# Local attention: where a tile's second scores stand among its packs of transposed probabilities and their value products

## The chip, the core and the metric

The program runs on one core of one Trainium2 chip. A core has five engines with a queue of their own each, which run in program order and wait for one another by semaphores: TensorE (PE, matrix products; PEld is its weight load), VectorE (DVE), ScalarE (ACT), GpSimd (POOL) and SyncE (SP, which here issues transfers). The metric is the time of one execution on the device in microseconds (us).

## The reference

The kernel computes a block with two modulated branches: a global attention with a second, geometric attention, and then two layers of local attention and gated feed-forward. The change is in the local attention, which for each of the two layers is

```python
h = shift_token(x)                       # second half of the channels from the token before
q, k, v = split(h @ wqkv)                # 8 heads of 64
q, k = rotary_xpos(l2norm(q) * qs, l2norm(k) * ksc)
# windows of 128 tokens; a window looks at its own keys and those of the window before
sim = einsum('bhwid,bhwjd->bhwij', bq * 8, bk)
sim = where((i < j) | (i > j + 128) | (j == -1), -max, sim)
attn = softmax(sim)
out = einsum('bhwij,bhwjd->bhwid', attn, bv)
x = x + out @ wo                         # the feed-forward follows
```

There are 2 x 2048 tokens of 256 channels, so 32 windows of 128 tokens, and two layers. Everything is float32.

## The kernel before

A tile is one window of 128 tokens; a layer has tiles 0 to 31, and each engine's part of the phase is a function `tile(t, p, more, first)` that is called for one tile after the other (p is t's parity; tiles 2 to 27 run in a loop of two tiles). `more` is 3 for tiles 0 to 28 and 2, 1, 0 for the last three. The order of the work on an engine is the order in which this function is written; there is no scheduler. The engines' tiles overlap: while tile t is in its softmax, PE already makes the products of t + 1 and t + 2 and transposes the input of t + 3.

PE's tile (L1522) before the change, in its order: the first scores (heads 0 to 3, `scores(t, p, 0)`, L1473: a product with the mask and four with the keys for two heads at a time); the last two value products of tile t - 1 (`weigh`, L1502); the queries of t + 2 (`make_queries`, L1451); the output projection of t - 1 (`project`, L1513); the second scores (heads 4 to 7); packs 0 and 1 (`transpose_probs`, L1489: a pack is the four 128 x 128 transposes of two heads' probabilities into one bank of `pt_ps`); the values of t + 1 (`make_values`, L1456); the transposed input of t + 3 (`make_later_input`, L1432); the first two value products of t; keys and queries of t + 1 transposed (L1465, L1469); the keys of t + 2 (`make_keys`, L1444); packs 2 and 3.

ACT's tile (L1615): squares for the norms of t + 1, the output copy of t - 1, the exponentials of packs 0 and 1, the copy of the values, the copy of pack 0 to SBUF (`copy_probs`, L1605), the exponentials of pack 2, the copy of pack 1, the first part of the input of t + 3 (`make_input`, L1571), the exponentials of pack 3, the copies of the transposed keys and queries, and the copies of packs 2 and 3.

DVE's tile (L1714): the maximum of the first scores (`maxima`, L1692), the norms of t + 1, the normalising of pairs 0 and 1 (`normalise`, L1701), the residual of t - 1, the maximum of the second scores, the keys of t + 1 scaled, the rotation of the queries of t + 2, the normalising of pair 2, the low part of the input of t + 3 (`make_low_input`, L1655), the normalising of pair 3, the rotation of the keys of t + 2. POOL's tile (L1782) has the inverse norms and two additions (L1774 for the queries, L1769 for the keys).

What ties the engines together around the change:

- A pack x waits for DVE's normalised pair x (`pn_done`, L1490), its copy on ACT for the pack (`pt_ready`, L1606), the value product x for the copy (`pt_done`, L1506).
- The second scores overwrite the bank of the first and wait for the exponentials of packs 0 and 1 (`p_done`, L1475); DVE's second maximum waits for the scores (`s_ready`, L1693), the exponentials of packs 2 and 3 for the maximum (`top_done`, L1598).
- The transposed input of t + 3 and the keys of t + 2 use the same bank, `in_ps[:, 1, :]`. ACT copies the input from it and DVE reads it for the low part; the keys wait until DVE has done so (`ht_low`, L1446).
- POOL's addition of the queries of t + 2 waits until those of t + 1 have been transposed (`q_tr`, L1773).

Of the kernel before, what the change touches and what calls it, by code (L numbers as in the profile page):

```python
# [1347 lines left out]
def local_attention_phase(nc, S, W, io, layer, stage):  # L1348

    with ExitStack() as ctx:  # L1350
# [41 lines left out]
        with nc.Block() as block:  # L1392
# [32 lines left out]
            def _(pe):  # L1425
# [47 lines left out]
                def scores(t, p, half):  # L1473

                    pe.wait_ge(q["p_done"], 4 * at(t) + 2 * half + P0 + START)  # L1475
                    mask = mask_odd[:, :, :] if p else mask_even[:, ds(t // 2 % (NT // 2), 1), :]
                    for a in range(2):
                        pe.matmul(s_ps[:, a, :].rearrange("p (x n) -> p x n", x=2), S.ident_bf[:, :], mask.to_broadcast([P, 2, 2 * P]), start=True, stop=False)
                    if half == 0:
                        pe.wait_ge(q["q_t_done"], at(t) + 1 + START)  # L1480
                        pe.wait_ge(q["k_t_done"], at(t) + 1 + START)
                    for x in range(2):
                        for a in range(2):
                            rows = slice(a * LD, (a + 1) * LD)
                            last = pe.matmul(s_ps[:, a, x * 2 * P:(x + 1) * 2 * P], q_t[rows, 2 * half + x, :],  # L1485
                                             k_t[rows, 2 * half + x, :, :].rearrange("p s n -> p (s n)"), start=False, stop=x == 1)
                    last.then_inc(q["s_ready"], 1)

                def transpose_probs(t, x, more):  # L1489
                    pe.wait_ge(q["pn_done"], 4 * at(t) + x + 1 + START)  # L1490
                    if x < 2:
                        pe.wait_ge(q["pt_done"], 4 * at(t) + x - 2 + 1 + START)
                    elif more:
                        pe.wait_ge(q[("k_t_done", "q_t_done")[x - 2]], at(t) + 2 + START)
                    else:
                        pe.wait_ge(q["pt_done"], 4 * at(t) + x - 2 + 1 + START)
                    for a in range(2):
                        for s in range(2):
                            last = pe.transpose(pt_ps[:, x % 2, (2 * a + s) * P:(2 * a + s + 1) * P], probs[:, 2 * x + a, s * P:(s + 1) * P], S.ident[:, :])  # L1499
                    last.then_inc(q["pt_ready"], 1)  # L1500
# [21 lines left out]
                def tile(t, p, more, first=True):  # L1522
                    begins = first and t == 0
                    scores(t, p, 0)
                    if not begins:
                        weigh(t - 1, 2)
                        weigh(t - 1, 3)
                    if more >= 2:
                        make_queries(t + 2, p)
                    if not begins:  # L1530
                        project(t - 1, more)
                    scores(t, p, 1)
                    transpose_probs(t, 0, more)
                    transpose_probs(t, 1, more)
                    if more:
                        make_values(t + 1, 1 - p)
                    if more == 3:
                        make_later_input(t + 3, 1 - p, not begins)
                    weigh(t, 0)
                    weigh(t, 1)  # L1540
                    if more:
                        transpose_keys(t + 1)
                        transpose_queries(t + 1)
                    if more >= 2:
                        make_keys(t + 2, p, more - 1)
                    transpose_probs(t, 2, more)
                    transpose_probs(t, 3, more)
# [21 lines left out]
            @block.scalar  # L1569
            def _(act):  # L1570
                def make_input(u, p, reused=True):  # L1571
                    act.wait_ge(q["ht_ready"], at(u) + 1 + START)
                    if reused:
                        act.wait_ge(q["v_ready"], at(u) - 1 + START)
                    act.activation(ht[:, p, 0, :, :].rearrange("p k n -> p (k n)"), in_ps[:, 1, 0:CC * P], ACT.Copy).then_inc(q["ht_done"], 1)

                def make_squares(u):

                    act.wait_ge(q["rot_q"], at(u) + 1 + START)
                    act.wait_ge(q["rot_k"], at(u) + 1 + START)  # L1580
                    act.wait_ge(q["norm_done"], at(u) + START)
                    act.activation(sq[:, :, :].rearrange("p h d -> p (h d)"), in_ps[:, 0:2, :].rearrange("p a n -> p (a n)"), ACT.Square).then_inc(q["sq_done"], 1)  # L1582

                def make_values(u, p):
                    act.wait_ge(q["v_ready"], at(u) + 1 + START)
                    act.wait_ge(q["pv_done"], 4 * at(u) + P0 + START)
                    act.activation(v[:, p, :], in_ps[:, 2, :], ACT.Copy).then_inc(q["v_done"], 1)

                def make_keys(u, p):
                    act.wait_ge(q["k_tr"], at(u) + 1 + START)  # L1590
                    act.activation(k_t[:, :, p, :], pt_ps[:, 0, :].rearrange("p (x n) -> p x n", x=PAIRS), ACT.Copy).then_inc(q["k_t_done"], 1)

                def make_queries(u):
                    act.wait_ge(q["q_tr"], at(u) + 1 + START)
                    act.activation(q_t[:, :, :], pt_ps[:, 1, :].rearrange("p (x n) -> p x n", x=PAIRS), ACT.Copy).then_inc(q["q_t_done"], 1)  # L1595

                def exponentials(t, p, x):
                    act.wait_ge(q["top_done"], 2 * at(t) + x // 2 + 1 + START)  # L1598
                    for a in range(2):
                        hd = 2 * x + a  # L1600
                        last = act.activation(probs[:, hd, :], s_ps[:, a, x % 2 * 2 * P:(x % 2 + 1) * 2 * P], ACT.Exp,  # L1601
                                              bias=bias[:, hd:hd + 1], scale=inv[:, p, hd:hd + 1], accum_out=den[:, hd:hd + 1])
                    last.then_inc(q["p_done"], 1)

                def copy_probs(t, x):  # L1605
                    act.wait_ge(q["pt_ready"], 4 * at(t) + x + 1 + START)  # L1606
                    act.wait_ge(q["pv_done"], 4 * at(t) + x - 1 + P0 + START)
                    act.activation(pt[:, x % 2, :, :].rearrange("p s n -> p (s n)"), pt_ps[:, x % 2, :], ACT.Copy).then_inc(q["pt_done"], 1)  # L1608

                def copy_output(t):  # L1610
                    act.wait_ge(q["pv_done"], 4 * at(t) + 4 + P0 + START)
                    act.wait_ge(q["y_ready"], at(t) + START)
                    act.activation(o_t[:, :, :].rearrange("p x n -> p (x n)"), o_ps[:, :], ACT.Copy).then_inc(q["o_done"], 1)

                def tile(t, p, more, first=True):  # L1615
                    begins = first and t == 0
                    if more:
                        make_squares(t + 1)
                    if not begins:
                        copy_output(t - 1)  # L1620
                    exponentials(t, p, 0)
                    exponentials(t, p, 1)
                    if not begins:
                        make_values(t, p)
                    copy_probs(t, 0)
                    exponentials(t, p, 2)
                    copy_probs(t, 1)
                    if more == 3:
                        make_input(t + 3, 1 - p)
                    exponentials(t, p, 3)  # L1630
                    if more:
                        make_keys(t + 1, 1 - p)
                        make_queries(t + 1)
                    copy_probs(t, 2)
                    copy_probs(t, 3)

                make_input(0, 0, False)
                make_input(1, 1, False)
                if stage:
                    stage.normalise(act, GROUPS - 2, 0)  # L1640
                    stage.normalise(act, GROUPS - 1, 1)
                make_squares(0)
                act.wait_ge(q["setup"], 2 * (layer + 1) + START)
                make_values(0, 0)
                make_input(2, 0)
                make_keys(0, 0)
                make_queries(0)

                W.load_up(act, S, io, layer)
                tiles(act, tile)  # L1650
                copy_output(LAST)

# [524 lines left out]
```

## Time and profile before

| | us |
|---|---|
| median of 3 runs (2698.32 to 2711.17) | 2700.52 |
| the profiled execution | 2706.18 |
| its span, first to last instruction | 2704.5 |
| PE busy | 2493.1 (92%) |
| DVE busy | 2169.6 (80%) |
| ACT busy | 1582.9 (59%) |
| POOL busy | 570.9 (21%) |
| mean granted clock of TensorE, share of full speed | 0.955 |

The shares are averages over stages with different limits. The two local attention phases lie at about 1250 to 1746 us and 1975 to 2465 us of the span, each followed by a feed-forward. A matmul's end in the profile is modelled, so that durations of neighbours overlap; what a group of products costs PE is read from the distance between the starts of one group and the next (the pitch). An idle time in brackets at a row's end is followed by what ended it.

### The profile page before, as it was taken

Reading aid. Unit: us, or ns where it says so; the run is one execution under the profiler, and the core shown is the slowest. Engines: PE = TensorE matmul, PEld = TensorE weight load, DVE = VectorE, ACT = ScalarE, POOL = GpSimd, SP = SyncE. Lnnn points to the kernel's source line nnn. Section 1 sums busy time; section 2 is a strip of 40 time slices with the busy share of each in tenths; the row PEclk is TensorE's granted clock in tenths of the full one; section 3 lists DMA queues with packets and bytes.
Section 4 is the critical chain, followed back from the end, with each engine's and each line's share of the span. In section 5 each row is a group of like instructions: output and inputs, shape, how many; then the busy total and the mean of one; then the engine's idle time right before and its main releaser. Section 6 shows DMA issues by size and latency. Waiting matters only on the chain. (4 is left out here: it accounts for less than half of the span.)

```text
span 2704.5 us, 44774 instructions
## 1 busy us (share of the span) xinstructions
PE 2493.1 (92%) x13944; PEld 1528.7 (57%) x13944; DVE 2169.6 (80%) x4533; ACT 1582.9 (59%) x3493; POOL 570.9 (21%) x411
## 2 busy tenths in 40 slices
PE   6777999999999999997999999799989999997998
PEld 3333333333333333345777777588767777775777
DVE  5888999999999999977888888555558888884665
ACT  3543676666666766653666666544346666664342
POOL 2211011101010110116433333100033333331000
PEclk8786999999999999998999999899989999998999
DMA  3344354555544544454000000220020000001111
GB/s 130 121 127 129 99 135 115 135 130 129 127 111 111 133 120 120 110 196 142 17 18 16 20 17 18 76 75 22 1 63 10 8 10 8 10 18 42 58 58 40
DMA packets 124229, 204.41 MB, mean 76 GB/s; under 512 B 22224, under 2 KB 71440, under 8 KB 120768
## 3 DMA queue, kind: packets, MB, share of 16 engines
q1 hardware_dynamic: 111344, 169.86, 22.7%
q0 software_dynamic: 8688, 21.27, 2.8%
q10 hardware_dynamic: 4080, 11.86, 1.2%
q8 instruction: 57, 0.93, 0.2%
q14 instruction: 60, 0.49, 0.1%
HBM read 124.91 MB, written 54.13 MB: 66 GB/s over the span
## 5 line engine op out<-in xcount | busy, mean ns | idle before, releaser
L1101 ACT ACTIVATE probs<-st_ps 128x512 f32<-128x512 f32 (+3 forms) x640 | 338.9, 530 | 303.4 <-PE st_ps L1030 165.8
L1154 DVE SCALAR_TENSOR_TENSOR geo_x<-geo_rows,kp_t 128x512 f32<-128x512 f32 (+3 forms) x640 | 439.8, 711 | 3.7 <-ACT probs L1103 3.7
L1133 DVE TENSOR_REDUCE chunk_max<-a_ps 128x1 f32<-128x512 f32 (+3 forms) x640 | 359.0, 603 | 40.6 <-PE a_ps L1013 35.0
L1103 ACT ACTIVATE probs<-geo_x 128x512 f32<-128x512 f32 (+3 forms) x640 | 360.6, 563 | 14.2 <-DVE geo_x L1160 13.8
L1441 PE MATMUL local_in_ps<-w_local,local_ht 128*128 128x512 f32 x1152 | 321.8, 416 | 9.7 <-ACT local_sq L1582 5.5
L1601 ACT ACTIVATE local_probs<-local_s_ps,local_bias,local_inv 128x256 f32<-128x256 f32 x512 | 283.8, 567 | 15.8 <-DVE local_bias L1699 15.8
L1045 PE MATMUL o_ps<-probs,vx_first 128*33 128x512 f32 (+3 forms) x1280 | 275.3, 552 | 0.0
L1898 PE MATMUL ff_ag_ps<-ff_ht_parts,w 128*128 128x512 f32 (+1 forms) x1056 | 257.1, 402 | 17.5 <-DVE ff_gate L2007 9.2
L1045 PE MATMUL o_ps<-probs,vx_ 128*33 128x512 f32 (+3 forms) x1280 | 270.6, 545 | 0.0
L1608 ACT ACTIVATE local_pt<-local_pt_ps 128x512 f32<-128x512 f32 x256 | 145.8, 595 | 210.8 <-PE local_pt_ps L1499 210.8
L1695 DVE TENSOR_REDUCE local_top<-local_s_ps 128x4 f32<-128x1024 f32 x128 | 156.8, 1225 | 116.3 <-PE local_s_ps L1485 116.3
L1441 PEld LDWEIGHTS local_in_ps<-w_local,local_ht 128*128 128x128 f32 x1152 | 207.2, 193 | 58.0 <-issue 19.0
L1898 PEld LDWEIGHTS ff_ag_ps<-ff_ht_parts,w 128*128 128x128 f32 (+1 forms) x1056 | 198.1, 190 | 71.5 <-DVE ff_gate L2007 17.2
L1706 DVE TENSOR_SCALAR local_probs<-local_probs,local_rden 128x256 f32<-128x256 f32 x512 | 222.4, 477 | 9.0
L1780 POOL TENSOR_TENSOR local_inv<-local_norm,half 128x16 f32<-128x16 f32 x64 | 186.5, 2913 | 168.4 <-DVE local_norm L1684 102.2
L1911 PE MATMUL ff_y_ps<-ff_w,ff_act_t 128*128 128x256 f32 x1152 | 149.5, 285 | 14.5 <-DVE ff_act_t L2013 13.9
L1509 PE MATMUL local_o_ps<-local_pt,local_v_ring 128*64 128x128 f32 x2048 | 154.4, 282 | 5.0 <-ACT local_pt L1608 4.0
L1911 PEld LDWEIGHTS ff_y_ps<-ff_w,ff_act_t 128*128 128x128 f32 x1152 | 140.5, 190 | 21.2 <-DVE ff_act_t L2013 21.0
L1013 PE MATMUL a_ps<-k_first,q_first 96*128 96x512 f32 (+2 forms) x320 | 122.3, 458 | 30.7 <-DVE chunk_max L1133 14.9
L1774 POOL TENSOR_TENSOR local_qk_nat<-local_rot_c,local_rot_s 128x512 f32<-128x512 f32 x64 | 84.7, 1323 | 299.1 <-PE local_pt_ps L1462 298.0
L1485 PE MATMUL local_s_ps<-local_k_t,local_q_t 64*128 64x256 f32 x1024 | 146.1, 404 | 0.6 <-ACT local_q_t L1595 0.6
L1949 ACT ACTIVATE ff_gate<-ff_ag_ps,b 128x512 f32<-128x512 f32 x96 | 66.0, 687 | 132.4 <-PE ff_ag_ps L1898 83.9
(199 smaller groups left out, 4209.5 us busy)
## 6 DMA issues: line engine op xcount, KB each, us to landing
geo_rows<-geo SPq DMA_DIRECT2D x64, 512.0 KB, 7.7
piece_lo<-in_pieces POOLq DMA_DIRECT2D x15, 768.0 KB, 5.8
weight_parts<-piece_hi SPq DMA_DIRECT2D x15, 768.0 KB, 3.4
weight_parts<-piece_lo SPq DMA_DIRECT2D x15, 768.0 KB, 6.0
raw<-out_t SPq DMA_DIRECT2D x128, 64.0 KB
shares_in<-shares SPq DMA_DIRECT2D x64, 128.0 KB, 5.0
q_first<-q_parts SPq DMA_DIRECT2D x24, 256.0 KB, 4.1
k_first<-k_parts SPq DMA_DIRECT2D x24, 256.0 KB, 6.4
```

The source lines that it names most:

```text
L1045: ins = pe.matmul(o_ps[kind * HALF:kind * HALF + VW, g % 2, off:GTOK], vx[s][:, j, :], probs[:, i % PSLOTS, kind, off:GTOK], start=j == 0, ...
L1101: act.activation(probs[:, s % PSLOTS, 0, off:GTOK], st_ps[:, (b * NB + s) % STBANKS, off:GTOK], ACT.Exp).then_inc(q["st_used"], 1)
L1103: act.activation(probs[:, s % PSLOTS, 1, off:GTOK], geo_x[:, s % GSLOTS, off:GTOK], ACT.Exp).then_inc(q["probs_ready"], 1)
L1133: dve.reduce_max(chunk_max[:, it, c:c + 1], a_ps[:, n % ABANKS, 0:width], AX.X).then_inc(q["a_used"], 1)
L1154: ins = dve.scalar_tensor_tensor(out[:, off:GTOK], geo[:, 1, at], kp_t[:, j, ds(b, 1)].rearrange("p o -> p o"), geo[:, 0, at], ALU.add, AL ...
L1441: last = pe.matmul(in_ps[:, j, :], ht[:, p, a, k, :], w[:, b, k, j * INNER:(j + 1) * INNER], start=i == 0, stop=i == len(steps) - 1)
L1601: last = act.activation(probs[:, hd, :], s_ps[:, a, x % 2 * 2 * P:(x % 2 + 1) * 2 * P], ACT.Exp, bias=bias[:, hd:hd + 1], scale=inv[:, p, ...
L1695: dve.tensor_reduce(top[:, hs].rearrange("p (x a) -> p x a", x=2), s_ps[:, :, :].rearrange("p a (x n) -> p x a n", x=2), AX.X, ALU.max).th ...
L1706: last = dve.tensor_scalar(probs[:, hd, :], probs[:, hd, :], rden[:, hd:hd + 1], None, ALU.mult)
L1780: pool.tensor_tensor(inv[:, p, :], norm2[:, :], S.half[:, :], ALU.pow).then_inc(q["inv_done"], 1)
L1898: last = pe.matmul(ag_ps[0:rows, x % 2, half, :], w1[:, a, k, c0:c0 + rows], ht_parts[:, b, k, :], start=i == 0, stop=i == len(steps) - 1)
L1911: last = pe.matmul(y_ps[:, t, :], act_t[:, a, x, t * P:(t + 1) * P], w2[:, b, x, :], start=(x, i) == (0, 0), stop=x == HC - 1 and i == len ...
```

## The change

The second scores are moved behind packs 0 and 1, and the first two value products of the tile are moved up directly behind these scores. On ACT the copy of pack 1 is moved ahead of the exponentials of pack 2, so that both copies stand together. The other engines' programs are as they were.

```diff
@@ PE, tile(t, p, more, first) @@
                     if not begins:
                         project(t - 1, more)
-                    scores(t, p, 1)
                     transpose_probs(t, 0, more)
                     transpose_probs(t, 1, more)
+                    scores(t, p, 1)
+                    weigh(t, 0)
+                    weigh(t, 1)
                     if more:
                         make_values(t + 1, 1 - p)
                     if more == 3:
                         make_later_input(t + 3, 1 - p, not begins)
-                    weigh(t, 0)
-                    weigh(t, 1)
                     if more:
                         transpose_keys(t + 1)
                         transpose_queries(t + 1)
@@ ACT, tile(t, p, more, first) @@
                     copy_probs(t, 0)
+                    copy_probs(t, 1)
                     exponentials(t, p, 2)
-                    copy_probs(t, 1)
                     if more == 3:
                         make_input(t + 3, 1 - p)
                     exponentials(t, p, 3)
```

On PE, in tile 1 of layer 0, from the queries' product (the first row) and the projection (L1519) on; L1478 and L1485 are the second scores, L1499 packs 0 and 1, L1509 the value products, L1441 the products of values and then keys, L1429 the transposed input, L1462 the transposed keys and queries:

```order
 L1441 MATMUL local_in_ps<-w_local,local_ht 128x512 x6
 L1519 MATMUL local_in_ps<-wo_local,local_o_t 128x256 x4
+L1499 MATMUL local_pt_ps<-ident,local_probs 128x128 x8
 L1478 MATMUL local_s_ps<-local_mask_odd,ident_bf 128x512 x2
 L1485 MATMUL local_s_ps<-local_k_t,local_q_t 128x256 x4
-L1499 MATMUL local_pt_ps<-ident,local_probs 128x128 x8
+L1509 MATMUL local_o_ps<-local_pt,local_v_ring 64x128 x8
 L1441 MATMUL local_in_ps<-w_local,local_ht 128x512 x6
 L1429 MATMUL local_in_ps<-ident,mod 128x128 x2
-L1509 MATMUL local_o_ps<-local_pt,local_v_ring 64x128 x8
 L1462 MATMUL local_pt_ps<-ident,local_qk_nat 128x128 x8
 L1441 MATMUL local_in_ps<-w_local,local_ht 128x512 x6
```

Before, two packs, the values' product, the input and the value products stood between the second scores and the transposed keys; now only the value products, the values' product and the input do.

On ACT, in the same tile, from the exponentials of packs 0 and 1 (L1601) and the copy of the values (L1587) on; L1608 are the copies of packs, L1575 the copy of the input:

```order
 L1601 ACTIVATE local_probs,local_den<-local_s_ps,local_bias,local_inv 128x256 x4
 L1587 ACTIVATE local_v_ring<-local_in_ps 128x512
-L1608 ACTIVATE local_pt<-local_pt_ps 128x512
-L1601 ACTIVATE local_probs,local_den<-local_s_ps,local_bias,local_inv 128x256 x2
-L1608 ACTIVATE local_pt<-local_pt_ps 128x512
+L1608 ACTIVATE local_pt<-local_pt_ps 128x512 x2
+L1601 ACTIVATE local_probs,local_den<-local_s_ps,local_bias,local_inv 128x256 x2
 L1575 ACTIVATE local_ht<-local_in_ps 128x256
```

The copies of packs 0 and 1 stand next to each other, ahead of the exponentials of pack 2 that stood between them.

## Rows read from the trace of the kernel before

**Rows 1.** Busy by stretch: start:end, length, PE, PEld, DVE, ACT, POOL, PEclk, DMA, GB/s

```profile
1290.00:1700.00 410.00, 408.76 (x2910) 304.96 (x2909) 341.78 (x760) 283.19 (x731) 153.72 (x85) 1.00 0.06 18
1757.00:1947.00 190.00, 181.08 (x1036) 153.56 (x1034) 110.65 (x222) 80.06 (x121) 7.05 (x7) 1.00 0.11 37
```

**Rows 2.** Waits of PEld, 1290 to 1700: waiter, releaser, total us, times, longest

```profile
PEld local_o_ps L1509 <- ACT local_pt L1608: 7.1, 28, 0.3
```

**Rows 3.** Timeline of PE, one tile: start us, length, engine, line, operation, tiles, count

```profile
1364.27 0.59 PE L1478 MATMUL local_s_ps<-local_mask_even,ident_bf 128*128 x2
...
1365.86 1.09 PE L1499 MATMUL local_pt_ps<-ident,local_probs 128*128 128x128 f32 x8
1366.70 1.64 PE L1441 MATMUL local_in_ps<-w_local,local_ht 128*128 128x512 f32 x6
1368.18 0.38 PE L1429 MATMUL local_in_ps<-ident,mod 128*128 128x128 f32 x2
1368.49 1.34 PE L1509 MATMUL local_o_ps<-local_pt,local_v_ring 128*64 128x128 f32 x16
1369.76 1.09 PE L1462 MATMUL local_pt_ps<-ident,local_qk_nat 128*128 128x128 f32 x8
1370.61 1.63 PE L1441 MATMUL local_in_ps<-w_local,local_ht 128*128 128x512 f32 x6
1372.08 1.08 PE L1499 MATMUL local_pt_ps<-ident,local_probs 128*128 128x128 f32 x8
1373.00 0.59 PE L1478 MATMUL local_s_ps<-local_mask_odd,ident_bf 128*128 128x512 bf16 x2
...
1374.59 1.09 PE L1509 MATMUL local_o_ps<-local_pt,local_v_ring 128*64 128x128 f32 x16
1375.61 1.67 PE L1441 MATMUL local_in_ps<-w_local,local_ht 128*128 128x512 f32 x6
```

**Rows 4.** Timeline of DVE, the same tile

```profile
1364.21 0.62 DVE L1706 TENSOR_SCALAR local_probs<-local_probs,local_rden 128x256 f32<-128x256 f32 x2
...
1365.97 1.23 DVE L1695 TENSOR_REDUCE local_top<-local_s_ps 128x4 f32<-128x1024 f32 x1 [0.73 <-PE local_s_ps L1485]
...
1369.38 0.62 DVE L1706 TENSOR_SCALAR local_probs<-local_probs,local_rden 128x256 f32<-128x256 f32 x2
1369.91 0.42 DVE L1657 TENSOR_TENSOR local_ht<-local_in_ps,local_ht 128x256 fp32r<-128x256 f32 x1
...
1370.72 1.73 DVE L1706 TENSOR_SCALAR local_probs<-local_probs,local_rden 128x256 f32<-128x256 f32 x2
```

**Rows 5.** Timeline of DVE, the second instruction of pair 2 alone

```profile
1369.64 0.35 DVE L1706 TENSOR_SCALAR local_probs<-local_probs,local_rden 128x256 f32<-128x256 f32 x1
```

**Rows 6.** Timeline of ACT, the same tile

```profile
1367.43 0.56 ACT L1601 ACTIVATE local_probs<-local_s_ps,local_bias,local_inv 128x256 f32<-128x256 f32 x1 [0.21 <-DVE local_bias L1699]
...
1368.53 0.59 ACT L1608 ACTIVATE local_pt<-local_pt_ps 128x512 f32<-128x512 f32 x1
1369.01 0.39 ACT L1575 ACTIVATE local_ht<-local_in_ps 128x256 fp32r<-128x256 f32 x1
```

**Rows 7.** Timeline of POOL, the same tile

```profile
1371.01 1.30 POOL L1774 TENSOR_TENSOR local_qk_nat<-local_rot_c,local_rot_s 128x512 f32<-128x512 f32 x1 [4.81 <-PE local_pt_ps L1462]
```

**Rows 8.** Timeline of PEld, the same tile, the second value product

```profile
1369.17 0.42 PEld L1509 LDWEIGHTS local_o_ps<-local_pt,local_v_ring 128*64 128x64 f32 x8 [0.27 <-ACT local_pt L1608]
```

**Rows 9.** Timelines of POOL and of DVE, the start of layer 1

```profile
1989.62 1.27 POOL L1769 TENSOR_TENSOR local_qk_nat<-local_rot_c,local_rot_s 128x512 f32<-128x512 f32 x1 [2.60 <-PE local_pt_ps L1462]
1989.68 0.74 DVE L1669 TENSOR_TENSOR local_rot_s<-local_in_ps,table 128x256 f32<-128x256 f32 x2
```

**Rows 10.** Busy by stretch, as rows 1, in the global attention

```profile
466.50:480.20 13.70, 11.50 (x63) 4.82 (x62) 13.36 (x30) 7.01 (x17) 1.11 (x3) 1.00 0.57 133
480.20:483.60 3.40, 3.40 (x10) 0.83 (x10) 3.37 (x7) 1.60 (x5) 0.76 (x2) 0.50 0.70 190
```

## The prediction, made before the changed kernel was run

> **What bounds the kernel now.** I read the views in this order. First the busy time by stretch [rows 1]: in the middle of the local attention (1290 to 1700 us, layer 0) PE is busy for 408.8 of 410 us at a granted clock of 1.00, while DVE is at 83%, ACT at 69% and POOL at 37%. The reader is to see that this stage is paced by PE's queue: whatever PE waits for there is added to the time, tile by tile, and a wait taken from another engine is worth nothing. Second the waits of PE's weight loads in that stretch [rows 2]: besides short gaps of issue, one real wait comes in every tile, 28 times for 7.1 us, 0.25 us each: the value products (L1509) wait for a copy of a pack (L1608). Third the timelines of one even tile t, which starts its second scores at 1364.27, on PE [rows 3], DVE [rows 4, 5], ACT [rows 6] and POOL [rows 7]. There the reader is to see the second loop in which PE and DVE hold each other. DVE's maximum of the second scores starts at 1365.97, 0.11 after the pitch end of those scores (1365.86), and DVE then works without a break down to the low part of the input of tile t + 3 (L1657), which ends at 1369.91 + 0.42 = 1370.33. PE's key product of tile t + 2 (L1441) needs that low part, because it overwrites the same bank of in_ps, and it starts at 1370.61. So this wait is satisfied today with 0.28 us to spare. The change works on exactly this distance.
>
> **The change part by part.** I count from P, the end of the projection (1364.27), and use pitches, start to start, of [rows 3]: a pair of packs 0.84, so 0.42 a pack; the second scores with their mask 1.59; the value product of t + 1 1.48; the input transposes 0.31; keys and queries transposed 0.85; the key product 1.47; packs 2 and 3 0.92. The value products cost 1.27 here, and 1.02 where they need not wait (1374.59 to 1375.61).
>
> Packs 0 and 1 now stand first. Pack 0 needs the first normalised pair, done before the second pair starts at 1364.21 [rows 4]: no wait. Pack 1 needs the second pair, which ends at 1364.83, P + 0.56. A release takes about 0.05: the copy of pack 1 ends at 1368.53 + 0.59 = 1369.12 [rows 6] and the weight load behind it starts at 1369.17 [rows 8]. So pack 1 starts at P + 0.61 instead of P + 0.42: a new wait of 0.19.
>
> The second scores then run from P + 1.03 to P + 2.62, 1.03 later than now. The value products stand behind them. The copies of 0.59 each [rows 6] are no longer queued behind two exponentials, and 1.59 us of scores cover them, so the old wait goes: minus 0.25. They end at P + 3.64. Should the copies not be covered, at most the old 0.25 comes back.
>
> Then come the value product of t + 1 (to P + 5.12), the input transposes (P + 5.43), keys and queries transposed (P + 6.28), and the key product is next. Its partner on DVE moves with the scores: the maximum starts at P + 2.62 + 0.11 = P + 2.73, and from its start to the end of the low part the rows take 1370.33 - 1365.97 = 4.36 us [rows 4]. DVE's order is not changed, and there is no idle time in those 4.36 us to be squeezed out. Nor does ACT hold it: the exponentials of pack 2 start 1.46 after the maximum [rows 4, 6], P + 4.19, and take 1.10, after which the copy of the input follows; it is bound by the input transposes, which start at P + 5.12 and take 0.38 [rows 3], so it starts near P + 5.6 and, at 0.39 [rows 6], is over near P + 6.0, while DVE comes to the low part at P + 2.73 + 3.94 = P + 6.67. So the low part ends at P + 7.09, the key product starts at P + 7.14 and PE waits 7.14 - 6.28 = 0.86 us. That is the heart of the forecast: between the second scores and the key product PE used to have 0.84 us of packs and 0.25 us of waiting, and both are taken out from under a DVE chain of 4.36 us.
>
> What is queued behind the waiting key product on PE is everything: packs 2 and 3, the next tile's first scores, its products and its projection. DVE's rotation of the keys waits for it too (k_ready), as do the copies on ACT, so all of them slide with it, and none catches up, since after P the tile again depends on PE's start. Pack 3 adds nothing: its normalising follows the low part, and even held back until POOL's addition is over (below, near P + 8.0) its pair of 0.62 [rows 4] ends at about P + 8.7, before P + 7.14 + 1.47 + 0.42 = P + 9.03. No instruction of DVE, POOL or SP moves, and the loads of SP hang on the input transposes, one tile and more ahead.
>
> The sum for a tile: + 0.19 - 0.25 + 0.86 = + 0.80 us. From below it is 0.72, if the 0.08 by which packs 2 and 3 now exceed packs 0 and 1 (0.92 against 0.84) goes away; from above about 1.0, if each of the two new resumptions costs a further 0.1 until PE is at pitch again. I take 0.82. It is paid by tiles that issue an input for t + 3, 0 to 28, so 29 in each layer and 58 in all: 58 x 0.82 = 47.6 us. The last three tiles of a layer have no input in this bank and don't wait for it; the very last has nothing to cover the scores that now come 1.03 later, and I add 1 us for each layer. Together + 50 us. The profiled execution took 2706.2 us (span 2704.5, 1.7 outside it), 5.7 above the median of 2700.5; added to the first it gives 2756, to the median 2751. I state the latter.
>
> One neighbour decides whether it stays there. POOL's addition of the queries (L1774) waits for the end of the transposed queries. DVE's all-SBUF normalising pays for meeting it: the pair at 1370.72 took 1.73 instead of 0.62, and ended 0.14 after POOL's addition of 1.30 [rows 4, 7]. After the change the transposes end at about P + 5.43 + 1.09 = P + 6.52, and POOL is ready at P + 6.57 at the earliest. The second instruction of the normalising of pair 2 starts 3.67 us after the maximum [rows 4, 5], at P + 6.40, so it is ahead by 0.17 us. The low part is next and lies beside POOL, but it reads PSUM, and two such products of L1669 beside POOL took their usual 0.74 [rows 9].
> The Trainium skill (SBUF — State Buffer, section "SBUF: two separate sides") says that the port pair shared by VectorE and GpSimd is an exclusive lock: whoever starts first has it for its whole instruction and the other fully blocks. By that rule the sum stays as it is when the 0.17 us hold, since the normalising goes first, and it becomes the first rival when they don't; the rows of 1.73 agree with it.
>
> **The rivals.**
> POOL goes first. If the second instruction of pair 2 starts after POOL does, or the low part is blocked after all, DVE's chain grows by 1.73 - 0.62 = 1.11 us, the key product waits 1.97, and a tile costs about 1.93 more: 58 x 1.93 = 112, 2813 us. For it speaks that 0.17 us is little; against it that both sides follow from the end of the same scores at fixed offsets.
>
> The clock falls. In the first attention PE ran at 1.00 until 480.2, and after a stretch in which it was busy for 11.5 of 13.7 us it ran 3.4 us at 0.50 [rows 10]. Each such fall costs half of 3.4, 1.7 us; one in every fourth tile, 15 of them, would add 26, 2777 us. Against it: with a wait of 0.86 and one of 0.19 in a tile of 15.4 us (410 / 28 = 14.6 now [rows 1, 2]) PE would stay near 93%, and in the feed-forward it ran 190 us at 95% with 1.00 [rows 1].
> The Trainium skill (TensorE: Matmul & The Clock Gate, section "A second HAM failure mode: psum-queue depth-cycling") tells of a kernel in which short idle moments between groups of matmuls made the clock go up and down. By that rule the time is this rival's; the rows of the feed-forward speak against it here.
>
> Not slower. If the low part ended by P + 6.2, the key product would not wait, and the lost 0.25 and the new 0.19 would leave 0.06 a tile, 2697 us; without the wait of pack 1 as well, 60 x 0.25 = 15, 2686 us. The place is L1446's wait, and it decides from the point where DVE needs 3.5 us from maximum to low part. The rows give 4.36 of contiguous work, so only an input transposed or copied without its bank's wait could do it, which the program excludes. That the change doesn't do what it says is excluded by the order of instructions shown.
>
> **How the numbers follow.** Forecast 0.81, POOL first 0.07, the clock 0.05, not slower 0.07. The likeliest one's own range is 58 x 0.72 to 58 x 1.0, with the spread of the runs 2738 to 2768. To leave no more than 2 in 10 out I widen it a little to each side, to 2735 to 2775; POOL's case and not slower stay outside. 0.5% is 13.5 us, about what a measurement of this kernel can tell from no change: of the last rival I put 0.03 under that line and 0.04 within it, all others are slower, 0.93.
>
> **What would show it.** Right: in the local attention PE's key product (L1441) shows an idle time of 0.8 to 0.9 us ended by DVE's L1657, some 58 times; L1509's wait for L1608 is gone from the middle tiles; pack 1 (L1499) waits about 0.2 for L1706; DVE's idle time before its second maximum grows from 0.7 [rows 4] to about 1.8; the tile is 15.4 us instead of 14.6. POOL's rival would show the normalising of pair 2 at 1.7 us. Wrong would be a key product that starts without a wait, or a wait that ACT's copy of the input ends.

## The result, and the profile after

The changed kernel takes 2758.0 us (median of 4, 2751.2 to 2766.0) against 2701.6 of the kernel before in the same runs: ratio 1.0198, interval 1.0177 to 1.0218, so 48 to 59 us slower. The profiled execution took 2763.6, its span is 2762.0, 57.5 above the span before.

The busy time of the same stretch of layer 0 as [rows 1], with the same columns:

```profile
1290.00:1700.00 410.00, 386.84 (x2747) 292.03 (x2747) 304.21 (x713) 270.03 (x687) 146.66 (x79) 1.00 0.05 17
```

PE was busy for 408.8 of 410 us and is now for 386.8, 94.4%; the clock stays at 1.00, and every engine does less in the stretch. So time is lost to waiting, and the waits of PE's weight loads say where (as [rows 2]; the old wait of L1509 for L1608 is no longer among them):

```profile
PEld local_in_ps L1441 <- DVE local_ht L1657: 25.5, 26, 1.0
```

In each of 26 tiles the key product waits 0.98 us on average for the low part of the input. Over the whole execution it is 59.1 us, against 2.6 before:

```profile
L1441 PEld LDWEIGHTS local_in_ps<-w_local,local_ht 128*128 128x128 f32 x1152 | 206.7, 192 | 124.9 <-DVE local_ht L1657 59.1
```

The timeline of PE for one tile, from the end of the projection on, as [rows 3]:

```profile
1368.70 1.34 PE L1499 MATMUL local_pt_ps<-ident,local_probs 128*128 128x128 f32 x8
1369.88 0.59 PE L1478 MATMUL local_s_ps<-local_mask_even,ident_bf 128*128 x2
...
1371.47 1.09 PE L1509 MATMUL local_o_ps<-local_pt,local_v_ring 128*64 128x128 f32 x16
1372.49 1.67 PE L1441 MATMUL local_in_ps<-w_local,local_ht 128*128 128x512 f32 x6
1374.00 0.38 PE L1429 MATMUL local_in_ps<-ident,mod 128*128 128x128 f32 x2
1374.22 1.04 PE L1462 MATMUL local_pt_ps<-ident,local_qk_nat 128*128 128x128 f32 x8
1375.99 1.66 PE L1441 MATMUL local_in_ps<-w_local,local_ht 128*128 128x512 f32 x6 [0.73 <-DVE local_ht L1657]
1377.49 1.03 PE L1499 MATMUL local_pt_ps<-ident,local_probs 128*128 128x128 f32 x8
1378.36 0.59 PE L1478 MATMUL local_s_ps<-local_mask_odd,ident_bf 128*128 128x512 bf16 x2
...
1384.19 1.38 PE L1499 MATMUL local_pt_ps<-ident,local_probs 128*128 128x128 f32 x8
```

Packs 0 and 1 come first, with a pitch of 1.18 instead of 0.84: pack 1 waits. The value products take 1.02 and do not wait. The pitch of the transposed keys and queries is 1.77 (1374.22 to 1375.99) instead of 0.85: behind them stands the wait. This tile is 15.49 us (1368.70 to 1384.19). DVE, as [rows 4], and POOL, as [rows 7], in the same tile:

```profile
1368.64 0.62 DVE L1706 TENSOR_SCALAR local_probs<-local_probs,local_rden 128x256 f32<-128x256 f32 x2
...
1371.59 1.23 DVE L1695 TENSOR_REDUCE local_top<-local_s_ps 128x4 f32<-128x1024 f32 x1 [1.90 <-PE local_s_ps L1485]
...
1374.99 0.61 DVE L1706 TENSOR_SCALAR local_probs<-local_probs,local_rden 128x256 f32<-128x256 f32 x2
1375.52 0.42 DVE L1657 TENSOR_TENSOR local_ht<-local_in_ps,local_ht 128x256 fp32r<-128x256 f32 x1
...
1376.13 1.02 DVE L1706 TENSOR_SCALAR local_probs<-local_probs,local_rden 128x256 f32<-128x256 f32 x2
```

```profile
1375.40 1.34 POOL L1774 TENSOR_TENSOR local_qk_nat<-local_rot_c,local_rot_s 128x512 f32<-128x512 f32 x1 [4.78 <-PE local_pt_ps L1462]
```

DVE idles 1.90 us ahead of the second maximum, then needs 4.35 us to the end of the low part (1375.94), and PE starts 0.05 later. POOL's addition comes behind the normalising of pair 2 (0.61, undisturbed) and beside the low part (0.42, undisturbed); it holds up pair 3 (1.02), which nobody waits for now.

### The profile page after: what moved, and what is told of

Same layout as the page of the kernel before. It is cut to its first block and busy times, and to the rows that moved or that the text cites. A ratio compares the mean times of both kernels' runs of the same rounds, so it can differ in the third digit from the quotient of the medians.

```text
span 2762.0 us, 44774 instructions
## 1 busy us (share of the span) xinstructions
PE 2500.6 (91%) x13944; PEld 1543.2 (56%) x13944; DVE 2133.1 (77%) x4533; ACT 1591.1 (58%) x3493; POOL 572.2 (21%) x411
## 5 line engine op out<-in xcount | busy, mean ns | idle before, releaser
L1601 ACT ACTIVATE local_probs<-local_s_ps,local_bias,local_inv 128x256 f32<-128x256 f32 x512 | 282.5, 563 | 155.0 <-DVE local_bias L1699 155.0
L1441 PE MATMUL local_in_ps<-w_local,local_ht 128*128 128x512 f32 x1152 | 323.7, 418 | 52.1 <-DVE local_ht L1657 46.9
L1441 PEld LDWEIGHTS local_in_ps<-w_local,local_ht 128*128 128x128 f32 x1152 | 206.7, 192 | 124.9 <-DVE local_ht L1657 59.1
L1608 ACT ACTIVATE local_pt<-local_pt_ps 128x512 f32<-128x512 f32 x256 | 146.3, 596 | 116.2 <-PE local_pt_ps L1499 110.5
L1706 DVE TENSOR_SCALAR local_probs<-local_probs,local_rden 128x256 f32<-128x256 f32 x512 | 185.3, 403 | 9.0
L1499 PE MATMUL local_pt_ps<-ident,local_probs 128*128 128x128 f32 x1024 | 149.9, 279 | 18.2 <-DVE local_probs L1706 9.9
L1499 PEld LDWEIGHTS local_pt_ps<-ident,local_probs 128*128 128x128 f32 x1024 | 118.8, 142 | 52.8 <-DVE local_probs L1706 20.7
L1485 PE MATMUL local_s_ps<-local_k_t,local_q_t 64*128 64x256 f32 x1024 | 146.1, 404 | 0.6 <-ACT local_q_t L1595 0.6
```

Of the source, the lines that this page charges most:

```text
L1441: last = pe.matmul(in_ps[:, j, :], ht[:, p, a, k, :], w[:, b, k, j * INNER:(j + 1) * INNER], start=i == 0, stop=i == len(steps) - 1)
L1706: last = dve.tensor_scalar(probs[:, hd, :], probs[:, hd, :], rden[:, hd:hd + 1], None, ALU.mult)
```

## The experiments

Theory: the key product of t + 2 waits for DVE's chain from the second maximum to the low part (4.36 us), and the change took the packs out from over this chain. The rivals were that the loss comes from the value products' place, from ACT's order, from pack 1's wait, or from PE's order as such. All ratios are against the kernel before on the same chip.

**DVE's chain longer, PE and ACT untouched.** In the kernel before, with `spare` a new tile that nobody reads (its allocation is left out here):

```diff
                     dve.tensor_tensor(rot_c[:, g, :, :], x, table[...], ALU.mult)
+                    for k in range(2 if g == 0 else 0):
+                        dve.tensor_reduce(spare[:, k, :], x, AX.X, ALU.max)
```

> The kernel before, PE and ACT untouched, with two more reductions on DVE in the rotation of the queries (128x512 from PSUM into a spare tile that nobody reads), which make DVE's chain from the second maximum to the low part of the input about 1.2 to 1.3 us longer. Theory (what counts is that chain against PE's work between second scores and key product): the slack of 0.28 is used up and the key product waits about 1.0 us for L1657 in 58 tiles, 58 us more, ratio 1.018 to 1.024. Rival (DVE's idle time of about 2 us in a tile takes the added work; the change's loss is in PE's order itself): ratio under 1.005.

Ratio 1.0214 (1.0171 to 1.0257). Its waits of PEld, 1290 to 1700 us (lines are one higher here):

```profile
PEld local_in_ps L1442 <- DVE local_ht L1658: 27.6, 26, 2.3
...
PEld local_o_ps L1510 <- ACT local_pt L1609: 6.8, 27, 0.3
```

The same wait with about the same price (27.6 / 26 = 1.06) in a kernel whose PE and ACT programs are those of before, the old wait of L1509 included. A loss of the change's size comes without moving anything on PE: a longer chain alone suffices.

**ACT's part alone.** The kernel before with

```diff
                     copy_probs(t, 0)
+                    copy_probs(t, 1)
                     exponentials(t, p, 2)
-                    copy_probs(t, 1)
```

> The kernel before with the change's ACT part alone (copy of pack 1 ahead of the exponentials of pack 2), PE as before. Theory (the loss is the key product's wait for the low part of the input, made by moving the scores): no such wait comes, L1509's wait of 0.25 us a tile goes; at most 60 x 0.25 = 15 us are won, 2687, and less if packs 2 and 3, now 0.25 earlier, meet pair 3, whose normalising POOL's addition holds up: 2687 to 2702. Rival (the copy in front of the exponentials delays them and all that hangs on them): slower by 0.5 us a tile or more, 2730 and over.

Ratio 0.9912 (0.9890 to 0.9935), 2684.4 us: half of the change is a gain, of 24 us (18 to 30 by the interval), more than the 15 expected at most. PE, then DVE and POOL, in one tile:

```profile
1376.96 1.09 PE L1499 MATMUL local_pt_ps<-ident,local_probs 128*128 128x128 f32 x8
...
1379.61 1.09 PE L1509 MATMUL local_o_ps<-local_pt,local_v_ring 128*64 128x128 f32 x16
1380.63 1.09 PE L1462 MATMUL local_pt_ps<-ident,local_qk_nat 128*128 128x128 f32 x8
1381.48 1.67 PE L1441 MATMUL local_in_ps<-w_local,local_ht 128*128 128x512 f32 x6
1382.99 1.03 PE L1499 MATMUL local_pt_ps<-ident,local_probs 128*128 128x128 f32 x8
1383.86 0.59 PE L1478 MATMUL local_s_ps<-local_mask_even,ident_bf 128*128 x2
```

```profile
1381.54 0.62 DVE L1706 TENSOR_SCALAR local_probs<-local_probs,local_rden 128x256 f32<-128x256 f32 x2
1381.87 1.43 POOL L1774 TENSOR_TENSOR local_qk_nat<-local_rot_c,local_rot_s 128x512 f32<-128x512 f32 x1 [4.79 <-PE local_pt_ps L1462]
```

The value products have a pitch of 1.02 (1.27 before), and packs 2 and 3 of 0.87 (0.92 in [rows 3], 1.08 in the tile behind it, 1386.66 to 1387.74). The second gain was not foreseen: without a copy ahead of them the exponentials of pack 3 end earlier, 4.21 us after the start of the second maximum instead of 4.52; pair 3 is normalised ahead of POOL's addition and takes 0.62 instead of 1.73. In this stretch PE has no wait left that another engine ends, and this kernel beats both. Nor has it anything to spare: from the end of the second scores to the key product it is 1381.48 - 1376.96 = 4.52 us, which is DVE's 4.36 with the two latencies of 0.16 in all (0.11 from the scores to the maximum, 0.05 from the low part to PE).

**POOL's part of that gain, by itself.** The kernel before with one wait more on POOL:

```diff
                     invert(t + 1, 1 - p)
+                    pool.wait_ge(q["pn_done"], 4 * at(t) + 4 + START)
                     add_queries(t + 2)
```

> The kernel before with POOL's addition of the queries held until pair 3 is normalised. Theory: pair 3 takes 0.62 instead of 1.73, packs 2 and 3 lose their wait of 0.08 to 0.18, all else is hidden under PE: ratio 0.996 to 1.000; what the ACT part alone won beyond the 0.25 of L1509 comes from here. Rival (pair 3 is not on PE's way at all): 1.000 with packs 2 and 3 as far apart as before; or, if POOL's later additions hold up the keys, over 1.000.

Ratio 0.9977 (0.9963 to 0.9990), as the theory has it. Pair 3 takes 0.62, and the tiles, which were 14.56 and about 14.75 us long by turns, are all 14.53, 0.12 less on average: about 6 us of the 24 (3 to 10 by the interval) are pair 3's.

**The scores alone.** The changed kernel with the value products back at their old place:

```diff
                     scores(t, p, 1)
-                    weigh(t, 0)
-                    weigh(t, 1)
                     if more:
                         make_values(t + 1, 1 - p)
                     if more == 3:
                         make_later_input(t + 3, 1 - p, not begins)
+                    weigh(t, 0)
+                    weigh(t, 1)
```

> The changed kernel with the first two value products back at their old place behind the input transposes; scores behind packs 0 and 1, ACT as changed. Theory: the value products stay between scores and key product, so the distance on PE and DVE's chain are as in the changed kernel and the key product waits about as long: 2750 to 2765. Rival (the value products directly behind the scores, or the later input, cost the time): back to within 15 us of the kernel before, 2690 to 2717.

Ratio 1.0201 (1.0178 to 1.0225), and L1441 waits 22.5 us in 27 tiles for L1657. The place of the value products neither makes nor heals the loss while DVE's chain is the longer one.

**The value products alone.** The changed kernel with the second scores back ahead of the packs:

```diff
+                    scores(t, p, 1)
                     transpose_probs(t, 0, more)
                     transpose_probs(t, 1, more)
-                    scores(t, p, 1)
                     weigh(t, 0)
```

> The kernel before with the value products directly behind packs 0 and 1, and the ACT part; second scores ahead of the packs as before. Theory: the key product has its old distance and does not wait; the value products wait 0.4 to 0.5 for the copies of the packs just made, of which 0.25 were there before: ratio 1.000 to 1.010, with the wait at L1509. Rival (the value products' place makes the loss): ratio near 1.020, with L1441's wait.

Ratio 1.0111 (1.0092 to 1.0129): just above the theory's range, about half of the change's loss. The larger part is the expected wait: in the tile below the value products start 1.52 us after the packs (1364.66 and 1366.18), which take 0.84, so they wait 0.68, of which 0.25 were there before. But it was not the only one. Four views of one tile and the stretch: PE's value products wait for the copies; ACT's copy of the input waits for the input transposes; DVE's low part waits for that copy; and in PEld's waits, 1290 to 1700 us, the key product waits for the low part:

```profile
1366.18 1.09 PE L1509 MATMUL local_o_ps<-local_pt,local_v_ring 128*64 128x128 f32 x16 [0.42 <-ACT local_pt L1608]
```

```profile
1369.11 0.39 ACT L1575 ACTIVATE local_ht<-local_in_ps 128x256 fp32r<-128x256 f32 x1 [1.50 <-PE local_in_ps L1429]
```

```profile
1369.53 0.43 DVE L1657 TENSOR_TENSOR local_ht<-local_in_ps,local_ht 128x256 fp32r<-128x256 f32 x1 [0.73 <-ACT local_ht L1575]
```

```profile
PEld local_in_ps L1441 <- DVE local_ht L1657: 8.1, 27, 0.3
```

So there is a second, shorter chain to the key product: input transposed, copied by ACT, low part by DVE. The value products used to stand between input and keys and covered it; moved ahead, they leave only the 0.85 of transposed keys and queries, and 0.3 us a tile remain.

**Half the dose, twice.** The changed kernel with the second scores between pack 0 and pack 1, first with the value products directly behind pack 1 (this diff), then with them at their old place as well (the diff of the scores alone on top).

```diff
                     transpose_probs(t, 0, more)
-                    transpose_probs(t, 1, more)
                     scores(t, p, 1)
+                    transpose_probs(t, 1, more)
                     weigh(t, 0)
```

> The changed kernel with the second scores between pack 0 and pack 1, a dose half way between the two kernels. Theory: 0.42 of pack work is back between scores and key product, and the second value product waits about 0.4 for the copy of pack 1, which now follows the scores; so the key product waits only about 0.1 to 0.3 for L1657, and a tile is about 0.2 longer than before: ratio 1.000 to 1.008. Rival (any pack ahead of the scores costs the whole): ratio 1.018 or more.

> The second scores between pack 0 and pack 1, and the value products at their old place behind the input transposes; ACT's part as changed. Theory with a second chain (input transposed, copied by ACT, low part by DVE, 1.3 us, which the value products used to cover): the input now starts 1.0 earlier, that chain is covered again and only DVE's chain of 4.36 from the second scores counts; the key product starts about 0.2 later than before instead of 0.44 later, tile 14.8 to 14.9, ratio 1.001 to 1.006. Rival (the loss of the kernel with the scores between the packs comes from the scores alone): ratio 1.0096 as there.

The first: 1.0096 (1.0079 to 1.0113), a little over the theory's range. The second chain just seen is in it too: ACT's copy of the input ends at 1375.12 there, the low part starts at 1375.15, and by DVE's own 3.94 us from the second maximum (1371.01) it would have started at 1374.95. The second, planned when that chain was known: 1.0017 (0.9997 to 1.0037). L1441's wait, first and second:

```profile
PEld local_in_ps L1441 <- DVE local_ht L1657: 8.0, 27, 0.3
```

```profile
PEld local_in_ps L1441 <- DVE local_ht L1657: 12.5, 28, 0.4
```

In the second the wait is 0.45 and yet the kernel hardly loses, since L1509's old wait of 0.25 is gone from it. With no pack ahead of the scores, one and two, ACT's order the changed one and the value products at their old place in all three, the ratio goes from 0.9912 (ACT's part alone) over 1.0017 to 1.0201 (the scores alone), the tile from 14.33 over 14.77 to 15.52 us, and the key product's wait from nothing over 0.45 to 0.83; in the third, pack 1's wait is added.

**The wait taken away.** The changed kernel with DVE's low part ahead of the normalising of pair 2, without and with the wait on POOL shown above.

```diff
-                    normalise(t, 2)
                     if more == 3:
                         make_low_input(t + 3, 1 - p)
+                    normalise(t, 2)
                     normalise(t, 3)
```

> The changed kernel with DVE's low part of the input moved ahead of the normalising of pair 2. Theory: the low part ends 0.7 us earlier and the key product's wait falls from 0.98 to about 0.3; but the normalising of pair 2 then starts when POOL's addition of the queries runs, is held up by about 1 us, and packs 2 and 3 wait for it: 2740 to 2780, with the wait now at L1499 and not at L1441. Without POOL's part the theory would give 58 x 0.7 = 40 less, 2718. Rival (the wait at L1441 only shows a loss made elsewhere): 2758 with the wait of L1441 as before.

> The same with one wait more on POOL: its addition of the queries waits until pair 3 has been normalised. Theory: pairs 2 and 3 take 0.6 each, the key product waits about 0.3 and packs 2 and 3 hardly: about 14.7 to 14.9 a tile, 2702 to 2715. Rival (pack 1's wait or the moved scores themselves cost the time, not the chain to the low part): over 2740.

Ratios 1.0224 (1.0199 to 1.0248) and 1.0046 (1.0028 to 1.0064). Waits of PEld, 1290 to 1700 us, without the wait on POOL:

```profile
PEld local_pt_ps L1499 <- DVE local_probs L1706: 25.6, 54, 1.0
...
PEld local_in_ps L1441 <- DVE local_ht L1657: 7.8, 26, 0.3
```

The key product's wait fell from 0.98 to 0.3 as planned, and L1499's wait grew from 1.6 us in the changed kernel to 25.6, so (25.6 - 1.6) / 26 = 0.92 us a tile came at packs 2 and 3, since the normalising of pair 2 met POOL:

```profile
1375.28 1.74 DVE L1706 TENSOR_SCALAR local_probs<-local_probs,local_rden 128x256 f32<-128x256 f32 x2
```

Ordered behind DVE, POOL no longer takes it: three quarters of the loss are healed. The wait on POOL, worth 0.0023 in the kernel before, has no such gain of its own to make here, as packs 2 and 3 have the pitch of 0.87 in the changed kernel already (1377.49 to 1378.36). What is left (0.0046, about 12 us; by ratio at the upper end of the range expected, while the median of 2723.1 lies above it) goes with the 0.3 at the key product, pack 1's wait and the last tiles, all still in its trace; the three were not separated.

## Why the prediction was right, and where its terms were off

- **The key product's wait** (0.86 predicted) is there in every tile and ended by L1657; the load shows 0.98, and the pitch, by which it was predicted, 1.77 - 0.85 = 0.92. Added work on DVE makes it, and moving the low part takes two thirds of it away. DVE's 4.36 us were 4.35.
- **Pack 1's wait** was too small: 0.19 predicted, and the pitch grew by 1.18 - 0.84 = 0.34. The pair ends at 1368.64 + 0.62 = 1369.26, P + 0.56 as predicted, but PE resumed later than the 0.05 taken from a product's wait:

```profile
1369.38 0.42 PEld L1499 LDWEIGHTS local_pt_ps<-ident,local_probs 128*128 128x128 f32 x4 [0.32 <-issue]
```

  It came after 0.12, and the resumed pack takes 0.49 (from 1369.39 on) instead of 0.42. The scores end at P + 2.77 instead of P + 2.62, and the key product starts at P + 7.29 instead of P + 7.14. From the end of the scores the offset is 4.52 in both.
- **The value products' wait** (minus 0.25) went as predicted.
- **A tile**, from projection to projection: 15.52 on average against 14.65, so + 0.87 instead of + 0.82. The range of 0.72 to 1.0 held it. That the sum came so close is in part luck: the two new waits were 0.21 larger than predicted (0.34 and 0.92 for 0.19 and 0.86), while packs 2 and 3 became 0.05 and 0.21 shorter by turns and the input transposes 0.09 (0.22 for 0.31); of these the prediction had 0.08 at the packs, and only as its lower bound. From the projection of tile 0 to that of tile 28 layer 0 became 24.55 us longer and layer 1 24.39, together 48.9 for the 47.6 predicted.
- **The last three tiles** were the term most wrong in size: 1 us a layer was allowed. From the projection of tile 28 to the end of that of tile 31 layer 0 takes 45.19 instead of 41.00 (1723.77 to 1768.96 now, 1699.25 to 1740.25 before) and layer 1 45.55 instead of 40.99: 8.8 us in all. Most of it is in the last tile, in layer 0 3.3 us: from the end of tile 30's projection to the end of its own it is 15.04 (1753.92 to 1768.96) and was 11.74 (1728.51 to 1740.25). PE there, after the change, and its busy time in the 7.2 us before the clock fell and in the 6.8 us from there to the end (columns as [rows 1]):

```profile
1760.72 0.66 PE L1499 MATMUL local_pt_ps<-ident,local_probs 128*128 128x128 f32 x4 [2.58 <-DVE local_probs L1706]
...
1762.51 1.97 PE L1509 MATMUL local_o_ps<-local_pt,local_v_ring 128*64 128x128 f32 x16
1765.18 3.78 PE L1519 MATMUL local_in_ps<-wo_local,local_o_t 128*128 128x256 f32 x8 [0.70 <-ACT local_o_t L1613]
```

```profile
1755.00:1762.20 7.20, 4.18 (x37) 2.89 (x38) 3.19 (x9) 3.65 (x11) 0.00 (x0) 1.00 0.01 2
1762.20:1769.00 6.80, 6.07 (x27) 4.09 (x25) 0.00 (x0) 1.19 (x2) 0.00 (x0) 0.50 0.00 1
```

  The scores that come later leave a wait of 2.58. Behind it the clock is at 0.50, and the same products took 1.42 and 1.99 in the kernel before:

```profile
1736.15 1.42 PE L1509 MATMUL local_o_ps<-local_pt,local_v_ring 128*64 128x128 f32 x16
1738.26 1.99 PE L1519 MATMUL local_in_ps<-wo_local,local_o_t 128*128 128x256 f32 x8 [0.70 <-ACT local_o_t L1613]
```

  So 2.3 us of it, (1.97 - 1.42) + (3.78 - 1.99), come from the lower clock, and as much in layer 1 (1.98 and 3.78 there); without it the three tiles cost 4.1 us in all, still twice what was allowed. Whether the moved scores make the clock fall is not shown. ACT's part alone, with the scores at their old place and no wait above 1.25 in its last tile, has the same 3.78 at the end of layer 0 (first row). The scores alone, behind a wait of 2.59, ran at a mean of 0.59 from 1758.6 to 1762.8 and had 1.00 again for the last product (second row):

```profile
1727.15 3.78 PE L1519 MATMUL local_in_ps<-wo_local,local_o_t 128*128 128x256 f32 x8 [0.70 <-ACT local_o_t L1613]
```

```profile
1763.27 1.99 PE L1519 MATMUL local_in_ps<-wo_local,local_o_t 128*128 128x256 f32 x8 [0.70 <-ACT local_o_t L1613]
```

  The rival of the clock did not come in the stretch it was priced for, which stayed at 1.00.
- **POOL's rival** did not come: POOL's addition started 0.15 after the second instruction of pair 2 (1375.40 and 1375.25; predicted 0.17). With the low part moved it did come: pair 2 took 1.74, 1.12 more, where 1.11 was the price, and a tile 15.63 instead of the 14.86 with POOL held back, so 0.77 of it reached the time. The Trainium skill (SBUF — State Buffer, section "SBUF: two separate sides") has the pair of ports that VectorE and GpSimd share as an exclusive lock that goes to whoever starts first. The runs agree that one blocks the other: pair 3 ahead of POOL took 0.62 and POOL 1.43; pair 3 with POOL between its two instructions took 1.73 and POOL 1.30. There the second instruction is shown as started 0.02 ahead of POOL (1370.99 and 1371.01), so who was first can't be read from starts that lie so close.
- **Not seen** was that the ACT half of the change has a value of its own: it was booked as 0.25 a tile. It brought 0.32 (14.65 to 14.33), since it also turned the order of DVE and POOL at pair 3. And the second chain, input to key product, was worked out only as hidden; it is, as long as the first one is longer.

## What to carry to other kernels

Where two engines take turns, write down for each product the distance on its own queue between the event that starts the other engine's chain and the instruction that waits for its end, and compare it with that chain: here 4.75 us against 4.36 and 0.16 of latencies, so 0.23 could be spared, and the change took away 0.84 and 0.25. Busy time doesn't show this slack, the two timelines do. And a change of two halves is worth running as halves: here ACT's half won 24 us (ratio 0.9912) and PE's half lost some 77 on top of it (1.0198 against 0.9912).

## What the runs showed of the hardware

- Which of DVE and POOL comes first is decided by a few tenths, and a copy moved on ACT turned it: a pair of SBUF-only scalings took 0.62 ahead of POOL's addition and 1.73 when POOL got in between; a product that reads PSUM took 0.42 with POOL running beside it.
- A wait of 0.98 in every tile of 15.5 us, with PE at 94.4% over the stretch, left the granted clock at 1.00. In the last tile of layer 0 PE was busy for 4.2 of 7.2 us at 1.00 and then had 6.8 us at 0.50 (1.2 instead of 2.4 GHz); what decides it is open, as ACT's part alone, with no wait above 1.25 there, fell too.
- PE resumed 0.05 after the low part and 0.12 after a normalised pair; why the second is slower was not tried.
